# Biases of the output projection behind their own weights, attention scores in native float32, and a new order

## The chip, the core and the metric

The program runs on one core of a Trainium2 chip. The core has five engines with instruction queues of their own: TensorE (PE in the profile; its weight loads, PEld, are listed apart), VectorE (DVE), ScalarE (ACT), GpSimd (POOL) and SyncE (SP), which here only issues transfers. They work at the same time and meet at semaphores. The metric is the device time of one execution in microseconds.

## The reference, cut to what matters

```python
h = rmsnorm(coords[token_ids] @ proj_w.T) * norm_w               # 16 x 256 tokens, D = 192
z = layernorm(h)
q, k, v = z @ Wq.T + bq, z @ Wk.T + bk, z @ Wv.T + bv
y = softmax(q @ k.T / sqrt(192)) @ v                             # per sequence of 256
h = h + y.transpose(0, 2, 1).reshape(B, S, D) @ Wc.T + bc
z = layernorm(h)
# 8 experts, the two best of each token by sigmoid(z @ router_w.T) + balance_bias, and a shared one
h = h + square(relu(z @ w_fc_sh)) @ w_proj_sh + sum_over_2(share * (square(relu(z @ w1[e])) @ w2[e]))
```

The output is h, float32, for 4096 tokens.

## The kernel before

**Groups.** The 4096 tokens are worked in eight groups of 512 (`STEPS`), two sequences each. For a group: GpSimd gathers rows of `coords` (`gather`, L557, four indirect transfers). PE transposes them (L1261, slot GT), Scalar copies them, and PE multiplies them with the projection (`embed`, L1273, slot E). Scalar sums squares (L709), Vector weighs the result into `Fw` (L895) and takes statistics. GpSimd raises to the power -1/2 (`ln` and `rms`, L603, L596). Vector and Scalar normalize into `xn` (L934, L718) and PE transposes that (L1284, slot XT).

**Products of the attention.** The operands are split in two float32r parts, a high one by Scalar and a low one by Vector: `X0h`, `X0l`, and `X1`, which holds both parts of the last 64 features. `qk(g, c)` (L1290, slots QK) makes Q and K in three blocks c of five products, of 512 columns each. Blocks 0 and 1 are the first 128 features of Q and K, block 2 the last 64 of both. Two banks, `A`, take them in turn, so block 2 waits for what block 0 left to be read. `qk_hi` (Scalar, L735 to L739) copies a block with its bias to float32r, and `qk_lo` (Vector, L953 to L958) writes what the rounding left. `value` (slots V) makes V. `scores(g, c)` (slots S) makes the scores of sequence c: for each of its two blocks of 128 queries `split5` issues five products of 256 columns into bank `B[c]`. Vector finds the maxima (L963), Scalar takes exponents (L750), PE transposes (slots PT) and attends (L1343, slots Y), Scalar scales Y (L764), and PE multiplies it with the output weights `WC` (`out_rows`, L1354, slots WC).

**The residual.** The reference transposes y and reads it again in rows. So the bias of V reaches the output as a pattern that is the same for all groups. `biases()` (PE, slot CB) makes it once by `out_rows` from rows that Vector spread (`spread`, slot YB), and Vector adds bc and stores it in `CB` (L981). GpSimd's `base(g)` scales `Fw` by the first norm's scale (L584) and adds `CB` (L587). Vector's `residual` adds the attention's output (L987).

**Experts.** After the second layernorm PE transposes (slot ZT), makes the shared expert (SU, SD) and the router's logits (RT), and ranks the tokens in their experts (L1395, slot RANK) from marks that Vector's `route` makes. GpSimd writes each token twice into the table `dispatched` (L634, eight indirect transfers). From there SP loads tiles of 128 rows of one expert. They are worked in 40 units of up to two tiles, and a unit has four steps on PE, TX, TU, TT and TD: turn the rows (L1433), multiply up (L1455 and L1457), turn, multiply down, with Scalar's and Vector's copies between. GpSimd scatters the results to `routed` (L656). At the end SP fetches `routed`, Vector adds it (L1161, L1166), and SP stores.

**What sets the order.** Each engine has its order written out in the table `AT`: a slot number for each step and group. An engine works its steps by rising slot. The slots of one engine say nothing of another engine's time. `JOBS` says which pair of PSUM banks each step takes, and in which order. GpSimd's slots GATHER of group 1 are 5 to 8, all ahead of its first `ln`.

**The start.** SP issues the loads in a fixed order: token ids, projection, Q/K and V weights, biases, the four pieces of `WC`, the router's and the shared expert's first weights, then four large pieces, the expert weights `W0` and `W1` (2.6 MB). The pieces of `WC` and all that comes behind them, 13 transfers, count on one semaphore, `s_raw[3]`. `biases()` is in slot 0 of PE and waits for all 13, as `shared_up` does in group 0.

```python
                pe.wait_ge(s_bv, 1)
                pe.wait_ge(s_raw[3], 16 * 13)
                for c in range(2):
                    out_rows(c).then_inc(s_bias, 1)
```

## Time and profile before

| | |
|---|---|
| device time, median of 3 runs | 432.29 us (430.24 to 433.96) |
| the profiled execution | 434.71 us, its span 432.9 us |
| PE busy | 353.3 us, 82% |
| Vector busy | 270.6 us, 63% |
| GpSimd busy | 248.1 us, 57% |
| Scalar busy | 179.5 us, 41% |
| granted clock of PE, mean | 0.958 |

```profile
PE   0033878989987999999989999999999997899850
POOL 7604841658748556837737574716654765666381
PEclk9997699989999989999999999999999999999995
DMA  5870100101112213301201211211231433443994
```

Each digit is the busy share of a fortieth of the span, 10.8 us, in tenths. PEclk is the clock that PE was granted, in tenths of its full speed. All times below are in us from the start of the span. The span is that of the profiled execution, whose own time is a little longer. Starts and lengths of matmuls overlap, since they are pipelined. A product in float32 (not float32r) is two instructions in the trace, each with a weight load of its own.

### The profile page before, as it was taken

The page shows a single profiled execution, that of the slowest core. Times are in us where ns is not written, and L with a number is a line of the kernel's source. Part 1 is how long each engine was busy: PE and PEld are TensorE (multiplying, and loading weights), DVE is VectorE, ACT ScalarE, POOL GpSimd, SP SyncE. Part 2 cuts the span into 40 slices and gives each one's busy share as a digit, 9 for nine tenths or more (in the row PEclk, how much of TensorE's full clock was granted, in tenths as well). Part 3 has the DMA queues.
Part 4 walks back from the last instruction along what each step waited for, and adds up shares of the span by engine and source line. Part 5 has one row for each costly group of instructions (what it writes and reads, how often), then busy time and mean ns, then how long its engine had stood idle before and what let it go on. Part 6 is the DMA issues. An engine that isn't in the chain of part 4 may idle for free.

```text
span 432.9 us, 7494 instructions
## 1 busy us (share of the span) xinstructions
PE 353.3 (82%) x2176; PEld 315.8 (73%) x2176; DVE 270.6 (63%) x847; ACT 179.5 (41%) x429; POOL 248.1 (57%) x302
## 2 busy tenths in 40 slices
PE   0033878989987999999989999999999997899850
PEld 0033667777775798888789888889979997899740
DVE  2204655878997886788787779577466332232772
ACT  2002575646535636644662664453432322323210
POOL 7604841658748556837737574716654765666381
PEclk9997699989999989999999999999999999999995
DMA  5870100101112213301201211211231433443994
GB/s 109 197 172 6 16 5 1 14 12 64 12 37 66 61 47 92 67 13 65 80 24 66 65 56 36 66 47 57 75 106 61 120 113 93 120 119 105 364 377 149
DMA packets 30952, 36.29 MB, mean 84 GB/s; under 512 B 7080, under 2 KB 25419, under 8 KB 30913
## 3 DMA queue, kind: packets, MB, share of 16 engines
q1 hardware_dynamic: 23072, 22.10, 18.0%
q0 software_dynamic: 7840, 13.72, 11.1%
q8 instruction: 19, 0.31, 0.3%
q14 instruction: 21, 0.16, 0.1%
HBM read 19.10 MB, written 18.06 MB: 86 GB/s over the span
## 4 chain that ended last, share of the span: by engine, by line
PE 38%; DVE 18%; DMA 10%; issue 10%; POOL 8%; SPq 8%; ACT 7%; POOLq 0%; DVEq 0%; ACTq 0%
POOL dispatched L634 5%; PE B L1354 5%; DMA W<-in_w_down 3%; PE F L1455 3%; PE F L1457 3%; SPq L499 3%; DMA routed<-HY,IDW 2%; SPq L500 2%; PE B L1343 2%; PE F L1433 2%; PE F L1413 2%; PE F L1414 2%; PE A L1455 2%; DVE mx L963 1%; ACT xn L718 1%
## 5 line engine op out<-in xcount | busy, mean ns | idle before, releaser
L634 POOL DMA_INDIRECT dispatched<-ZD,IDX x64 | 62.6, 978 | 70.2 <-DVE ZD L1070 36.9
L1354 PE MATMUL B<-WC,Y 128*128 128x192 f32 x144 | 30.3, 367 | 29.9 <-DMA W<-in_w_down 29.1
L656 POOL DMA_INDIRECT routed<-HY,XG x40 | 40.3, 1008 | 20.8 <-issue 13.0
L1354 PEld LDWEIGHTS B<-WC,Y 128*128 128x128 f32 x144 | 27.5, 217 | 30.6 <-issue 29.1
L1455 PE MATMUL F<-W,XT 128*128 x184 | 46.3, 334 | 2.2 <-ACT XT L814 1.7
L557 POOL DMA_INDIRECT G<-in_coords,rows x32 | 31.4, 982 | 25.3 <-PE F L1261 16.5
L1457 PE MATMUL F<-W,XT 128*128 x184 | 45.3, 328 | 0.0
L656 POOL DMA_INDIRECT routed<-HY,IDW x30 | 30.4, 1013 | 10.6 <-issue 8.5
L1455 PEld LDWEIGHTS F<-W,XT 128*128 128x128 f32 x184 | 32.3, 193 | 4.5 <-issue 4.0
L1457 PEld LDWEIGHTS F<-W,XT 128*128 128x128 f32 x184 | 32.7, 192 | 0.0
L814 ACT ACTIVATE XT<-F 128x512 f32<-128x512 f32 x24 | 14.1, 595 | 36.5 <-PE F L1433 36.5
L1343 PE MATMUL B<-V,PT 128*128 128x192 f32 x128 | 25.4, 351 | 0.4 <-ACT PT L756 0.4
L1343 PEld LDWEIGHTS B<-V,PT 128*128 128x128 f32 x128 | 22.6, 205 | 1.4 <-ACT PT L756 1.4
L1150 DVE TENSOR_TENSOR HY<-F,XG 128x384 f32<-128x384 f32 x20 | 11.0, 554 | 14.9 <-PE F L1457 14.8
L809 ACT ACTIVATE XT<-F 128x512 f32<-128x512 f32 x24 | 13.9, 596 | 15.3 <-PE F L1433 15.2
L750 ACT ACTIVATE Pr<-B,nb 128x256 f32<-128x256 f32 x32 | 14.9, 471 | 12.7 <-DVE nb L965 12.6
L1455 PE MATMUL A<-W,XT 128*128 x72 | 18.0, 332 | 0.7 <-ACT XT L809 0.4
L1143 DVE TENSOR_SCALAR HY<-F 128x384 f32<-128x384 f32 (+1 forms) x22 | 11.8, 535 | 10.8 <-PE F L1457 10.6
L1457 PE MATMUL A<-W,XT 128*128 x72 | 17.6, 326 | 0.0
L612 POOL TENSOR_TENSOR s<-mm,nhalf 128x4 f32<-128x4 f32 x8 | 8.4, 1052 | 14.9 <-DVE mm L919 14.8
L699 ACT ACTIVATE GTs<-F 128x256 f32<-128x256 f32 x8 | 3.0, 373 | 33.2 <-PE F L1261 33.2
L814 ACT ACTIVATE XT<-A 128x512 f32<-128x512 f32 x9 | 5.4, 598 | 26.3 <-PE A L1433 26.3
(274 smaller groups left out, 1072.3 us busy)
## 6 DMA issues: line engine op xcount, KB each, us to landing
XG<-dispatched SPq DMA_DIRECT2D x70, 97.0 KB, 2.0
out_y<-ACC SPq DMA_DIRECT2D x7, 384.0 KB, 5.1
Fw<-routed SPq DMA_DIRECT2D x4, 384.0 KB, 6.1
Pr<-routed SPq DMA_DIRECT2D x3, 384.0 KB, 5.2
PT<-routed SPq DMA_DIRECT2D x3, 384.0 KB, 5.7
V<-routed SPq DMA_DIRECT2D x3, 384.0 KB, 5.0
Y<-routed SPq DMA_DIRECT2D x3, 384.0 KB, 5.9
dispatched<-ZD,IDX POOLq DMA_INDIRECT x64, 2.4
```

Of the source, the lines that this page charges most:

```text
L499: row = sp.value_load(SEL[0:1, w, 0, k + t:k + t + 1], min_val=0, max_val=JUNK)
L557: pool.indirect_dma_start(out=G[g % 2][:, r, :], out_offset=None, in_=coords, in_offset=bass.IndirectOffsetOnAxis(ap=rows[:, g, r:r + 1], ...
L634: pool.indirect_dma_start(out=disp, out_offset=bass.IndirectOffsetOnAxis(ap=IDX[g % 2][:, c, r:r + 1], axis=0), in_=ZD[g % 2][:, c, r, :], ...
L656: pool.indirect_dma_start(out=routed, out_offset=bass.IndirectOffsetOnAxis(ap=to, axis=0), in_=HY[ring][:, t, :], in_offset=None, bounds_c ...
L750: last = act.activation(Pr[:, c, q, :], B[c][:, q * SEQ:(q + 1) * SEQ], ACT.Exp, bias=nb[:, c, q:q + 1], scale=SCALE, accum_out=rs[:, c, q ...
L809: act.activation(XT[k][:, :], PAIRS[k][0][:, :], ACT.Copy).then_inc(s_tread[k], 1)
L814: act.activation(XT[k][:, :], PAIRS[k][0][:, :], ACT.Square).then_inc(s_tread[k], 1)
L1143: dve.tensor_scalar(HY[SLOT[u]][:, 0:m, :], two(PAIRS[k][1])[:, 0:m, :], 0.0, None, ALU.max).then_inc(s_mread[k], 1)
L1343: last = pe.matmul(dst, PT[:, c, kt, qs], V[:, v, :], start=kt == 0, stop=kt == QT - 1, skip_group_check=True)
L1354: last = pe.matmul(dst, y, WC[:, wu, :], start=n == 0, stop=n == 1, skip_group_check=True)
L1455: pe.matmul(dst, src[:, t * P:(t + 1) * P], W0f[:, bass.ds(at, D)], start=True, stop=False, skip_group_check=True)
L1457: last = pe.matmul(dst, src[:, (2 + t) * P:(3 + t) * P], W1f[:, bass.ds(at, D)], start=False, stop=True, skip_group_check=True)
```

## The change

- **biases.** The four pieces of `WC` get a semaphore of their own, `s_wcl`, and `biases()` waits for that. `s_raw[3]` now counts 9 transfers. On PE `biases()` moves behind the transposes and the embedding of group 0 (slot 2); on Vector `bias_rows` moves from slot 2 to slot 6, behind group 0's weighing and statistics, and `tables` goes ahead of `spread`.
- **scores.** Scalar copies Q and K once, in float32 with the bias: `Q0`, `K0`, `Q1`, `K1` (`qk_copy`). `qk_lo` goes. Of the last 64 features, K's go to partitions 0 to 63 of `K1`, whose other partitions are zero; `Q1` takes block 2 whole, Q's in partitions 0 to 63 and K's, which meet the zeros, behind them. So block 2 needs two copies in place of three. `scores` has two native float32 products per block of queries in place of the five of `split5`. Q, K and V themselves are made as before.
- **base.** The residual's base moves off GpSimd: Scalar scales `Fw` in four instructions (`base_scale`), and Vector adds `CB` (`base_add`).
- **order.** `AT` and `JOBS` are written anew for all engines but SP.

```diff
--- before.py
+++ after.py
@@ -54,120 +54,116 @@
 
 AT = {
     "pe": {
-        "CB": 0,
-        "GT": (1, 4, 24, 42, 66, 98, 131, 160),
-        "E": (2, 5, 25, 43, 68, 100, 133, 164),
-        "XT": (3, 13, 37, 55, 78, 115, 142, 176),
+        "GT": (0, 4, 23, 44, 68, 93, 117, 143),
+        "E": (1, 5, 26, 46, 70, 95, 120, 146),
+        "CB": 2,
+        "XT": (3, 15, 35, 57, 82, 108, 134, 160),
         "QK": (
-            (6, 18, 44, 64, 91, 119, 158, 190),
-            (7, 19, 45, 65, 93, 120, 159, 192),
-            (8, 22, 47, 67, 95, 127, 162, 195),
+            (6, 18, 41, 62, 87, 113, 139, 165),
+            (7, 21, 43, 65, 89, 115, 141, 167),
+            (8, 22, 45, 66, 91, 118, 144, 169),
         ),
...
-        "V": ((9, 23, 48, 69, 97, 130, 166, 196), (11, 28, 53, 72, 105, 136, 170, 201)),
-        "S": ((10, 26, 52, 71, 102, 134, 168, 200), (12, 29, 54, 76, 107, 140, 174, 202)),
...
-        "Y": ((16, 35, 60, 80, 113, 144, 178, 207), (17, 36, 61, 84, 114, 149, 182, 208)),
-        "WC": ((20, 39, 62, 86, 118, 152, 184, 211), (21, 40, 63, 88, 121, 155, 185, 215)),
...
-        "TX": (83, 90, 99, 122, 123, 147, 148, 161, 181, 187, 209, 210, 218, 222, 224, 235, 236, 245, 246, 247,
...
+        "V": ((9, 24, 48, 67, 94, 128, 154, 171), (12, 28, 55, 78, 103, 129, 155, 179)),
+        "S": ((10, 25, 49, 69, 97, 122, 148, 173), (11, 29, 54, 72, 102, 127, 153, 178)),
...
+        "Y": ((16, 36, 59, 80, 106, 132, 158, 182), (17, 37, 61, 81, 107, 133, 159, 183)),
+        "WC": ((19, 39, 63, 84, 110, 136, 162, 186), (20, 40, 64, 85, 111, 137, 163, 194)),
...
+        "TX": (86, 112, 138, 164, 184, 188, 189, 197, 201, 207, 208, 220, 221, 222, 233, 234, 235, 245, 246, 250,
...
     "act": {
...
+        "BASE": (7, 15, 44, 65, 92, 117, 140, 166),
...
+        "Y": ((23, 45, 71, 93, 119, 145, 171, 192), (24, 46, 72, 94, 120, 146, 172, 193)),
...
     "dve": {
...
+        "BASE": (12, 19, 40, 64, 89, 115, 139, 165),
...
@@ -245,7 +241,8 @@
-        Q0h, Q0l, Q1, K0h, K0l, K1h, K1l = [sb(s, [P, GT], f32r) for s in ("Q0h", "Q0l", "Q1", "K0h", "K0l", "K1h", "K1l")]
+        Q0, Q1, K0, K1 = [sb(s, [P, GT]) for s in ("Q0", "Q1", "K0", "K1")]
@@ -465,10 +463,10 @@
-            sp.dma_start(WC[:, 0, :], w_c[0:P, :]).then_inc(s_raw[3], 16)
...
+            sp.dma_start(WC[:, 0, :], w_c[0:P, :]).then_inc(s_wcl, 16)
...
@@ -575,20 +573,9 @@
-            def base(g):
-                pool.wait_ge(s_xn, g + 1)
-                pool.wait_ge(s_xna, g + 1)
-                pool.wait_ge(s_sr, 2 * g + 2)
-                if g == 0:
-                    pool.wait_ge(s_cb, 2)
-                pool.tensor_tensor(Fw[g % 2][:, :, :], Fw[g % 2][:, :, :], sr1[g % 2][:, :].unsqueeze(2).to_broadcast([P, TR, D]),
-                                   ALU.mult).then_inc(s_base, 1)
-                pool.wait_ge(s_base, 2 * g + 1)
-                pool.tensor_tensor(Fw[g % 2][:, :, :], Fw[g % 2][:, :, :], CB[:, :, :], ALU.add).then_inc(s_base, 1)
-
             def rms(g):
                 if g >= 2:
-                    pool.wait_ge(s_base, 2 * g - 2)
+                    pool.wait_ge(s_bsc, g - 1)
...
@@ -719,6 +704,14 @@
+            def base_scale(g):
+                act.wait_ge(s_xn, g + 1)
+                act.wait_ge(s_xna, g + 1)
+                act.wait_ge(s_sr, 2 * g + 2)
+                for r in range(TR):
+                    last = act.activation(Fw[g % 2][:, r, :], Fw[g % 2][:, r, :], ACT.Identity, scale=sr1[g % 2][:, r:r + 1])
+                last.then_inc(s_bsc, 1)
@@ -729,14 +722,13 @@
-            def qk_hi(g, c):
+            def qk_copy(g, c):
                 act.wait_ge(s_qk, 3 * g + c + 1)
                 if c < 2:
-                    act.activation((Q0h, K0h)[c][:, :], A[1 - c][:, :], ACT.Identity, bias=bqk[:, c:c + 1]).then_inc(s_qkh, 1)
+                    act.activation((Q0, K0)[c][:, :], A[1 - c][:, :], ACT.Identity, bias=bqk[:, c:c + 1]).then_inc(s_qkc, 1)
                 else:
-                    act.activation(K1h[0:KD, :], A[1][KD:P, :], ACT.Identity, bias=bqk[KD:P, 2:3])
-                    act.activation(K1h[KD:P, :], A[1][KD:P, :], ACT.Identity, bias=bqk[KD:P, 2:3])
-                    act.activation(Q1[0:KD, :], A[1][0:KD, :], ACT.Identity, bias=bqk[0:KD, 2:3]).then_inc(s_qkh, 1)
+                    act.activation(K1[0:KD, :], A[1][KD:P, :], ACT.Identity, bias=bqk[KD:P, 2:3])
+                    act.activation(Q1[:, :], A[1][:, :], ACT.Identity, bias=bqk[:, 2:3]).then_inc(s_qkc, 1)
...
@@ -857,7 +851,7 @@
-            dve.memset(K1l[KD:P, :].bitcast(f32), 0.0).then_inc(s_ones, 1)
+            dve.memset(K1[KD:P, :], 0.0).then_inc(s_ones, 1)
@@ -947,17 +941,6 @@
-            def qk_lo(g, c):
-                dve.wait_ge(s_qkh, 3 * g + c + 1)
-                if c < 2:
-                    dve.scalar_tensor_tensor((Q0l, K0l)[c][:, :], A[1 - c][:, :], bqk[:, c:c + 1],
-                                             (Q0h, K0h)[c][:, :].bitcast(f32), ALU.add, ALU.subtract).then_inc(s_qkl, 1)
-                else:
-                    dve.scalar_tensor_tensor(K1l[0:KD, :], A[1][KD:P, :], bqk[KD:P, 2:3], K1h[KD:P, :].bitcast(f32),
-                                             ALU.add, ALU.subtract)
-                    dve.scalar_tensor_tensor(Q1[KD:P, :], A[1][0:KD, :], bqk[0:KD, 2:3], Q1[0:KD, :].bitcast(f32),
-                                             ALU.add, ALU.subtract).then_inc(s_qkl, 1)
...
@@ -981,9 +964,15 @@
+            def base_add(g):
+                dve.wait_ge(s_bsc, g + 1)
+                if g == 0:
+                    dve.wait_ge(s_cb, 2)
+                dve.tensor_tensor(Fw[g % 2][:, :, :], Fw[g % 2][:, :, :], CB[:, :, :], ALU.add).then_inc(s_base, 1)
...
-                dve.wait_ge(s_base, 2 * g + 2)
+                dve.wait_ge(s_base, g + 1)
...
@@ -1293,7 +1282,7 @@
                 if c == 2:
-                    pe.wait_ge(s_qkl, 3 * g + 1)
+                    pe.wait_ge(s_qkc, 3 * g + 1)
...
@@ -1305,7 +1294,7 @@
-                pe.wait_ge(s_qkl, 3 * g + 2 + c)
+                pe.wait_ge(s_qkc, 3 * g + 2 + c)
@@ -1313,7 +1302,7 @@
             def scores(g, c):
-                pe.wait_ge(s_qkl, 3 * g + 3)
+                pe.wait_ge(s_qkc, 3 * g + 3)
...
@@ -1321,8 +1310,9 @@
                 for q in range(QT):
-                    last = split5(B[c][:, q * SEQ:(q + 1) * SEQ], Q0h[:, qs], Q0l[:, qs], Q1[:, qs], K0h[:, ks],
-                                  K0l[:, ks], K1h[:, ks], K1l[:, ks], True)
+                    dst = B[c][:, q * SEQ:(q + 1) * SEQ]
+                    pe.matmul(dst, Q0[:, qs], K0[:, ks], start=True, stop=False, skip_group_check=True)
+                    last = pe.matmul(dst, Q1[:, qs], K1[:, ks], start=False, stop=True, skip_group_check=True)
@@ -1358,7 +1348,7 @@
                 pe.wait_ge(s_bv, 1)
-                pe.wait_ge(s_raw[3], 16 * 13)
+                pe.wait_ge(s_wcl, 16 * 4)
...
@@ -1405,7 +1395,7 @@
                 if g == 0:
                     pe.wait_ge(s_wz, 4)
-                    pe.wait_ge(s_raw[3], 16 * 13)
+                    pe.wait_ge(s_raw[3], 16 * 9)
```

## Rows read from the trace of the kernel before

**Rows 1.** The page's table of engines: busy us, share of the span, instructions

```profile
PE 353.3 (82%) x2176; PEld 315.8 (73%) x2176; DVE 270.6 (63%) x847; ACT 179.5 (41%) x429; POOL 248.1 (57%) x302
```

**Rows 2.** PE by stretch: us, busy us (instructions), granted clock, DMA share, GB/s

```profile
47.60:272.90 225.30, 206.09 (x1247) 0.97 0.17 43
...
272.90:417.70 144.80, 136.35 (x888) 1.00 0.40 125
```

**Rows 3.** PE's waits: engine, tile, line <- releaser: us in total, times, longest

```profile
PE B L1354 <- DMA W<-in_w_down: 29.1, 1, 29.1
...
PE F L1395 <- DVE M L1048: 6.5, 5, 2.0
...
PE B L1224 <- DVE Q L958: 4.1, 3, 1.9
...
PE A L1299 <- DVE Q0l L953: 1.1, 1, 1.1
```

**Rows 4.** Timeline of the start: start us, us, engine, line, operation

```profile
8.38 0.94 POOL L557 DMA_INDIRECT G<-in_coords,rows  x1 [0.31 <-issue]
...
9.66 0.60 SPq L471 DMA_DIRECT2D WC<-in_w_c  x1
...
17.85 0.94 POOL L557 DMA_INDIRECT G<-in_coords,rows  x1 [0.30 <-issue]
...
29.12 5.46 PE L1354 MATMUL B<-WC,Y 128*128 128x192 f32 x16 [29.12 <-DMA W<-in_w_down]
...
34.37 0.62 PE L1261 MATMUL F<-ident,G 128*128 128x128 f32 x2
...
36.60 0.56 DVE L895 TENSOR_TENSOR Fw<-F,normw 128x384 f32<-128x384 f32 x1 [1.42 <-PE F L1273]
```

**Rows 5.** Landings of the gathers issued at 8.38 us, then at 17.85 us

```profile
DMA to landing us min/median/max: 3.8/3.8/3.8
...
DMA to landing us min/median/max: 10.7/10.7/10.7
```

**Rows 6.** Timeline, from the first normalizing to the first Q/K product

```profile
41.04 0.86 DVE L934 TENSOR_SCALAR xn<-Fw,mm,sscl 128x192 f32<-128x192 f32 x3 [1.17 <-POOL sscl L603]
...
45.24 1.65 PE L1273 MATMUL F<-PJ,GTs 64*128 64x192 f32 x8 [0.56 <-ACT GTs L699]
...
47.66 0.76 PE L1299 MATMUL A<-X0h,QK0h 128*128 128x512 f32 x1 [0.77 <-DVE X L946]
```

**Rows 7.** Timeline of PE, scores of one half, second to tenth product and the next

```profile
111.02 0.28 PE L1225 MATMUL B<-K0l,Q0h 128*128 128x256 f32 x1
...
112.09 0.25 PE L1224 MATMUL A<-WV0h,X0h 128*128 128x192 f32 x1
```

**Rows 8.** Pieces of the chain that ended last: start us, us, engine, line

```profile
82.12 0.86 PE F L1414 x2
...
158.43 1.30 PE B L1354 x8
...
170.54 0.88 ACT ZD L773 x2
...
233.56 0.87 PE F L1433 x8
```

**Rows 9.** Groups by line and shape on Vector and GpSimd: busy us, mean ns, idle before

```profile
L953 DVE SCALAR_TENSOR_TENSOR Q0l<-A,bqk,Q0h 128x512 fp32r<-128x512 f32 x8 | 6.0, 747 | 5.0 <-ACT Q0h L735 5.0
...
L1161 DVE TENSOR_TENSOR ACC<-ACC,V 128x768 f32<-128x768 f32 x3 | 2.9, 951 | 5.9 <-DMA V<-routed 5.9
...
L587 POOL TENSOR_TENSOR Fw<-Fw,CB 128x768 f32<-128x768 f32 x8 | 14.5, 1815 | 0.6
```

**Rows 10.** Timeline of GpSimd near the end, one scatter

```profile
418.85 0.97 POOL L656 DMA_INDIRECT routed<-HY,IDW  x1 [0.31 <-issue]
```

**Rows 11.** PE between three groups' first Q/K products, columns as in 2

```profile
66.50:101.40 34.90, 30.48 (x181) 0.95 0.07 16
...
101.40:127.90 26.50, 23.64 (x143) 1.00 0.14 32
```

More of the change, by code:

```diff
@@ L144 @@
         "GATHER": (
[4 rows of a table removed]
[4 rows of a table added]
         ),
         "PRO": 4,
[L151 to L157 removed]
[8 rows of a table removed]
[L166 to L170 removed]
+        "LN": (9, 21, 29, 37, 60, 76, 92, 106),
+        "NUM": (10, 16, 48, 64, 82, 96, 110, 122),
+        "RMS": (15, 22, 30, 40, 61, 79, 93, 107),
+        "LN2": (23, 31, 53, 69, 86, 100, 114, 130),
+        "DBL": (26, 33, 55, 72, 90, 104, 119, 133),
+        "DISP": (
[8 rows of a table added]
+        ),
+        "SCAT": (73, 91, 105, 118, 129, 131, 132, 135, 136, 138, 139, 140, 142, 145, 147, 148, 149, 152, 154, 156,
+            158, 162, 165, 167, 169, 171, 173, 175, 179, 182, 184, 187, 189, 190, 191, 192, 193, 194, 195, 196),
+        "MSK": (-1, -1, -1, -1, -1, -1, -1, -1, -1, -1, -1, -1, -1, -1, -1, -1, -1, -1, -1, -1, 151, 153, 155, 157,
+            159, 164, 163, 168, 170, 172, 174, 176, 177, 178, 180, 181, 183, 185, 186, 188),
     },
@@ L373, in tower_kernel @@
         s_cb = sem("bias_rows_copied")
-        s_base = sem("first_residual_scaled")
+        s_bsc = sem("first_residual_scaled")
+        s_base = sem("bias_rows_added")
+        s_wcl = sem("output_weights_loaded")
         s_s = sem("pe_scores_made")
@@ L669, in _ @@
                         ln(g)
-                    if now == W["BASE"][g]:
-                        base(g)
                     if now == W["NUM"][g]:
@@ L822, in _ @@
                         normed(g)
+                    if now == W["BASE"][g]:
+                        base_scale(g)
                     if now == W["XN2"][g]:
@@ L836, in _ @@
                         if now == W["QK"][c][g]:
[L837 removed]
+                            qk_copy(g, c)
                     for c in range(2):
@@ L1178, in _ @@
                         normed(g)
+                    if now == W["BASE"][g]:
+                        base_add(g)
                     if now == W["XN2"][g]:
@@ L1189, in _ @@
                     for c in range(3):
-                        if now == W["QK"][c][g]:
-                            qk_lo(g, c)
                         if now == W["ROUTE"][c][g]:
```

52 lines of the change are left out of this document (21 added, 31 removed), and 130 rows, old and new, of tables (AT, JOBS).

## Prediction

> **What bounds the kernel now.** First the page's table of engines [rows 1]: TensorE (PE) is busy 82% of the span, and no other engine over 63%. So I read PE's time by stretch [rows 2]. From the first Q/K product at 47.6 us to the last product at 417.7 it works 206.09 + 136.35 = 342.4 of 370.1 us and idles 27.7. Ahead of it lie 47.6 us in which it can have done little, behind it 432.9 - 417.7 = 15.2 us in which the last tiles are scattered, fetched, added and stored. The list of PE's waits [rows 3] names the largest gap: 29.1 us in front of L1354, put down to a transfer of w_down. That is `biases()`, first in PE's order, which waits for 13 transfers on one semaphore. The timeline of the start [rows 4] shows how little of that it needs: its own four transfers are issued by 10.3 us and the last gather of group 0 by 9.4, and all other work of PE stands in line behind it. In the long stretch PE is 93% busy: there a microsecond of PE work costs a microsecond, and another engine's work costs only where PE waits for it.
>
> **The start.** Two edits go together: L1354 waits for its own four transfers, and PE's order begins with group 0's transposes and embedding. The last gather of group 0 is issued at 8.38 and lands 3.8 us later [rows 4, 5], at 12.2. From the transposes at 34.37 to Vector's first use of the embedding at 36.60 took 2.2 us [rows 4], so that comes at 14.4. The last of L1354's weights, issued at 9.66, is there by 13.5 at the gather's 3.8 us. L1354 runs from 14.5 in its present 5.5 us [rows 4] to 20.0. Vector's last add of it (0.56, its size being that of Vector's first use of the embedding) now stands ahead of its part of the normalizing, which begins near 20.6, where it began at 41.04 [rows 6]. From there to the first Q/K product took 47.66 - 41.04 = 6.6 us: 27.2.
>
> But the new order has group 1's transposes (slot 4) and embedding (slot 5) ahead of the first Q/K product (slot 6), as the old one had, and they need group 1's gathers. GpSimd's order up to these is untouched: the last is issued at 17.85, in the middle of the big weight transfers, and took 10.7 us to land where group 0's took 3.8 [rows 4, 5]. It lands at 28.55. Then transposes of 0.62 [rows 4], 0.56 for the copy, and the embedding's 1.65 [rows 6]: the first Q/K product starts near **31.5 instead of 47.66**, a gain of 16.1 us, and the gather's landing takes the place of the biases' wait. Had it landed in 3.8 us, 21.7, the product would start at 27.2 and the sum below would be 4.3 us less. The Trainium skill (DMA: Bandwidth & Descriptors, "Queues, rings and completion order") says that each DMA engine takes its queue rows in turn, packet by packet, and by that a gather should not sit out the other queue's weights, nearer to the 4.3 us less. The trace's 10.7 us speaks against counting on it.
>
> **Scores.** Per group and half, ten float32r products of 256 columns become four native ones, each two instructions. Nine of the old take 112.09 - 111.02 = 1.07 us [rows 7], ten 1.19. A native pair takes 0.86 us at 512 columns, and at 192 columns 1.30 / 4 = 0.325 [rows 8]; 256 columns lie between, by columns at 0.43. Four are 1.71 us. So +0.52 us, 16 times: **+8.3 us** of PE, all on its path. Ends: at the price of 192 columns 4 x 0.325 = 1.30, +1.8 us in all; at that of 512 columns 3.44, +36. Both pairs come to 1.7 ns per column, which excludes the far end: a straight line between them gives 0.43 too. I take 8.3 and keep 1.8 and, at 0.45 a pair, 10 for the range. The Trainium skill (TensorE: Matmul & The Clock Gate, "Back-to-back issue gap") gives columns / 2.4 + 2.5 ns from one product to the next, 109 ns for 256; by it the old ten are 1.09 us, and at the same 1.71 for the new four the edit costs 10 us. The trace has 119 ns, which I take.
>
> **What leaves the split.** Vector loses four instructions per group of 0.75 us [rows 9], 24 us in all; Scalar one of its three copies of the last part. Of this only what PE waits for counts: it waited for the lower halves of Q for 4.1 + 1.1 us [rows 3], **-5.2 us**. The rest is slack.
>
> **The residual's base.** GpSimd's two passes, the longer 1.81 us [rows 9], become four Scalar instructions over 192 elements (a pair takes 0.88 from one start to the next [rows 8], so some 1.75 for four) and one Vector add of 768 elements, 0.95 [rows 9], less than a third of the 3.0 that Vector is rid of per group. Queued behind them are, on Scalar, the copies of Q (group 0) and the turned probabilities and Y (BASE of groups 4 and 5 in slots 92 and 117, Y and PT of groups 3 and 4 in 93 and 118); on Vector, which waits for Scalar here, `locate` and the split of X. I cost it at nothing, hidden by PE's products for the neighbouring group; if that cover is gone it is at most 1.75 x 8 = 14 us. The other end is a gain: GpSimd's norm scales no longer queue behind the two passes.
>
> **The new order.** Ahead of the last group's first Q/K product the old order starts ten units of tiles (slots below 190), the new one four (below 165). A unit is sixteen instructions, 2 x 1.30 us, and two turns of 0.44 [rows 8], 3.5 us: six units, 21 us of PE, move behind it. That costs nothing as long as PE stays fed. Behind it, it should: a unit needs 3.5 us of PE, and of GpSimd two scatters of 0.97 + 0.31 us [rows 10].
>
> **Sum.** First Q/K product 31.5; PE's work 342.4 + 8.3 = 350.7; idle 27.7 - 5.2 = 22.5; end 15.2. Span 419.9. The profiled execution's time, 434.7, stands 1.8 over its span and 2.4 over the median of the runs shown, 432.3; so 0.6 below the span: 419.3, **419 us**.
>
> **Rivals.**
> 1. *The groups' own chain sets the pace, and the tiles moved out leave holes.* From one group's first Q/K product to the next the old kernel takes 34.9, then 26.5 us, in two stretches without tiles, with PE busy in 54.1 of 61.4 [rows 11]. My sum needs a mean of (225.3 - 21 + 7.3 - 5.2) / 7 = 29.5 [rows 2]. Behind the seventh interval are 144.8 + 21 + 1 = 166.8 us. The time is 31.5 + 7p + 166.8 + 15.2 - 0.6 = 212.9 + 7p: no gain at p = 31.3, slower by 1% from p = 32.0, and 457 us at the slower stretch's 34.9. For it: these two average 30.7, with 3.6 idle each. Against: 26.5 was possible, and the chain is now shorter by two Vector steps of 0.75 and a Scalar copy per group. 0.07, slower.
> 2. *The base delays what PE waits for on Scalar*, by its full 14 us: 433. For it: the order puts it directly ahead of copies that PE needs. Against: Scalar is busy in 41% of the span [rows 1], and PE has another group's products in between. 0.10, no change.
> 3. *The start gains nothing*: something else that the first product needs is held until the big weights are in and beyond, as group 1's gathers would be if they took 16 us longer. 432.3 + 8.3 - 5.2 = 435. Against: they had landed at 28.55. 0.04, no change.
> 4. *The rests shrink more.* PE's wait for the routing's marks (6.5 us [rows 3]) and other small ones go too, since Vector and GpSimd are relieved, or the gather lands early: the 22.5 halve to 11 or so. 408. 0.19, faster.
>
> **Chances.** The forecast 0.60, its own range 413 to 425 (scores from +1.8 to +10, the gather up to 4.3 early). Faster by over 1%, about what this kernel's timing tells from no change (under 428): 0.60 + 0.19 = 0.79. Within 1%: 0.10 + 0.04 = 0.14. Slower: 0.07. The range goes from rival 4 to rival 2, 408 to 433, and leaves out rivals 1 and 3.
>
> **What will show it.** Group 0's transposes near 12 us and L1354's first block near 14.5. The first Q/K product at 31 to 32, PE idle ahead of it until group 1's gathers have landed; at 27 the gather was early, at 36 or later my start is wrong. A native pair of the scores at 0.43 us and PE busy near 361 us. No wait of the scores on Vector. PE idle 16 to 28 us from the first Q/K product to the last product. The seven intervals at 29 to 30 us in the mean; above 32 rival 1 holds. PE waiting for Y with Scalar's scaling of the base ahead of it would be rival 2. Behind the last product still some 15 us; a longer end would be a cause that I have not seen.

## The result, and the profile after

| | before | after |
|---|---|---|
| device time, median | 432.58 us (430.24 to 433.96) | 396.13 us (395.12 to 397.16) |
| ratio to before | | 0.9163, 95% interval 0.9114 to 0.9212 |
| span of the profiled execution | 432.9 us | 395.4 us |

I had forecast 419, with 408 and 433 as the ends. The sign was right, the size was not: the gain is 36 us where I had 13.

The page of the kernel after, its table of engines (busy us, share of the span, instructions) and three of its rows by fortieths of the span, here 9.9 us each:

```profile
PE 352.4 (89%) x2144; PEld 313.8 (79%) x2144; DVE 241.3 (61%) x823; ACT 183.3 (46%) x453; POOL 221.5 (56%) x286
...
PE   0639999999999999999999999999998998999740
...
PEclk9977999999999999999999999999999999999985
DMA  5798000021113223210111111242143434444994
```

Against [rows 1]: PE has as much work as before, not 8.3 us more, and Vector has 29.3 us less. I had counted 24 less for the split and 7.6 more for the base, so 16.4 less. That leaves 12.9 us of Vector's time that no step of mine explains. It is the thread to the cause.

PE by stretch, cut at the first Q/K product, at that of the last group, and at the last product (columns as in [rows 2]):

```profile
0.00:29.40 29.40, 9.10 (x42) 7.01 (x42) 13.97 (x45) 9.42 (x25) 22.61 (x48) 0.91 0.81 163
29.40:213.30 183.90, 182.04 (x1069) 156.67 (x1067) 138.62 (x534) 118.61 (x320) 95.60 (x117) 0.99 0.20 42
213.30:380.60 167.30, 160.31 (x1033) 149.52 (x1032) 83.50 (x237) 55.29 (x108) 98.70 (x119) 1.00 0.40 122
380.60:395.40 14.80, 0.91 (x4) 0.62 (x4) 5.25 (x8) 0.00 (x0) 4.55 (x4) 0.56 0.60 225
```

My sum had 31.5, 206.4 (seven intervals of 29.5), 166.8 and 15.2 for these four, and the trace has 29.4, 183.9, 167.3 and 14.8. So 22.5 of the 24.5 us that the span lies below my 419.9 are in the second stretch. PE idles there 1.9 us where I had left 14.0, and works 182.0 us where I had 192.4.

PE's waits (as [rows 3]: in total, times, longest):

```profile
PE F L1250 <- DMA G<-in_coords,rows: 16.5, 2, 12.5
PE A L1273 <- ACT xn L703: 2.6, 1, 2.6
PE F L1423 <- DMA XG<-dispatched: 2.1, 3, 1.0
```

The biases' 29.1 us, the routing's marks (6.5) and the lower halves of Q (4.1 + 1.1) are gone from the list. What is left of size belongs to the start. Its timeline (start us, us, engine, line, operation, idle before it and releaser):

```profile
12.50 0.66 PE L1250 MATMUL F<-ident,G 128*128 128x128 f32 x2 [12.50 <-DMA G<-in_coords,rows]
...
15.31 3.73 PE L1344 MATMUL B<-WC,Y 128*128 128x192 f32 x16
...
17.88 0.95 POOL L555 DMA_INDIRECT G<-in_coords,rows  x1 [0.30 <-issue]
...
20.00 0.86 DVE L928 TENSOR_SCALAR xn<-Fw,mm,sscl 128x192 f32<-128x192 f32 x3 [0.23 <-POOL sscl L590]
...
26.56 0.69 PE L1250 MATMUL F<-ident,G 128*128 128x128 f32 x2 [4.03 <-DMA G<-in_coords,rows]
...
27.82 1.65 PE L1262 MATMUL F<-PJ,GTs 64*128 64x192 f32 x8 [0.56 <-ACT GTs L684]
...
29.40 0.79 PE L1288 MATMUL A<-X0h,QK0h 128*128 128x512 f32 x1
```

These answer to [rows 4, 6]. The start went as I had put it: group 0 at 12.5, the biases right behind it, and then PE stands until the last gather of group 1 has landed, 8.6 us after its issue (10.7 before).

The scores of one block of queries pair by pair, from the timeline:

```profile
60.34 0.59 PE L1314 MATMUL B<-K,Q 128*128 128x256 f32 x2
...
60.77 0.59 PE L1315 MATMUL B<-K,Q 128*128 128x256 f32 x2
```

From one pair to the next 0.43 us, the price that I had drawn between the two rows of [rows 8].

### The profile page after: what moved, and what is told of

Same layout as the page of the kernel before. It is cut to its first block, busy times and chain, and to the rows that moved or that the text cites. A ratio compares the mean times of both kernels' runs of the same rounds, so it can differ in the third digit from the quotient of the medians.

```text
span 395.4 us, 7413 instructions
## 1 busy us (share of the span) xinstructions
PE 352.4 (89%) x2144; PEld 313.8 (79%) x2144; DVE 241.3 (61%) x823; ACT 183.3 (46%) x453; POOL 221.5 (56%) x286
## 4 chain that ended last, share of the span: by engine, by line
PE 63%; DMA 12%; issue 7%; SPq 6%; POOL 5%; ACT 3%; DVE 2%; POOLq 1%; DVEq 0%
PE B L1344 5%; PE B L1333 5%; DMA routed<-HY,IDW 4%; PE B L1314 4%; PE B L1315 3%; PE F L1445 3%; PE F L1403 3%; PE F L1404 3%; PE F L1447 3%; SPq L497 3%; PE F L1414 3%; PE F L1415 3%; SPq L498 3%; POOL routed L643 2%; PE F L1423 2%
## 5 line engine op out<-in xcount | busy, mean ns | idle before, releaser
L621 POOL DMA_INDIRECT dispatched<-ZD,IDX x64 | 63.9, 999 | 54.4 <-DVE ZD L1059 37.8
L643 POOL DMA_INDIRECT routed<-HY,IDW x30 | 30.4, 1015 | 12.5 <-issue 10.9
L555 POOL DMA_INDIRECT G<-in_coords,rows x32 | 31.5, 983 | 10.0 <-issue 7.2
L1445 PEld LDWEIGHTS F<-W,XT 128*128 128x128 f32 x184 | 31.7, 190 | 2.8 <-issue 1.0
L1447 PEld LDWEIGHTS F<-W,XT 128*128 128x128 f32 x184 | 32.4, 190 | 0.0
L1344 PE MATMUL B<-WC,Y 128*128 128x192 f32 x144 | 26.4, 337 | 0.0
L1344 PEld LDWEIGHTS B<-WC,Y 128*128 128x128 f32 x144 | 24.3, 196 | 0.6 <-issue 0.4
L1333 PE MATMUL B<-V,PT 128*128 128x192 f32 x128 | 22.4, 327 | 0.0
L1333 PEld LDWEIGHTS B<-V,PT 128*128 128x128 f32 x128 | 20.6, 190 | 0.1
L1445 PE MATMUL A<-W,XT 128*128 x80 | 19.8, 330 | 0.3 <-ACT XT L801 0.3
L1314 PE MATMUL B<-K,Q 128*128 128x256 f32 x64 | 19.4, 385 | 0.7 <-ACT Q L731 0.7
L1447 PE MATMUL A<-W,XT 128*128 x80 | 19.5, 326 | 0.0
L1315 PE MATMUL B<-K,Q 128*128 128x256 f32 x64 | 19.0, 379 | 0.0
L1132 DVE TENSOR_SCALAR HY<-F 128x384 f32<-128x384 f32 (+1 forms) x22 | 11.8, 537 | 10.9 <-PE F L1447 10.7
L1250 PE MATMUL F<-ident,G 128*128 128x128 f32 x16 | 3.6, 315 | 16.5 <-DMA G<-in_coords,rows 16.5
```

Of the source, the lines that this page charges most:

```text
L555: pool.indirect_dma_start(out=G[g % 2][:, r, :], out_offset=None, in_=coords, in_offset=bass.IndirectOffsetOnAxis(ap=rows[:, g, r:r + 1], ...
L621: pool.indirect_dma_start(out=disp, out_offset=bass.IndirectOffsetOnAxis(ap=IDX[g % 2][:, c, r:r + 1], axis=0), in_=ZD[g % 2][:, c, r, :], ...
L643: pool.indirect_dma_start(out=routed, out_offset=bass.IndirectOffsetOnAxis(ap=to, axis=0), in_=HY[ring][:, t, :], in_offset=None, bounds_c ...
L1314: pe.matmul(dst, Q0[:, qs], K0[:, ks], start=True, stop=False, skip_group_check=True)
L1315: last = pe.matmul(dst, Q1[:, qs], K1[:, ks], start=False, stop=True, skip_group_check=True)
L1333: last = pe.matmul(dst, PT[:, c, kt, qs], V[:, v, :], start=kt == 0, stop=kt == QT - 1, skip_group_check=True)
```

## Experiments

### Each part alone, on the old order

**bias_only** is the kernel before with the biases' semaphore and `biases()` moved behind the embedding of group 0. **scores_only** has the native scores alone, **base_only** the residual's base on Scalar and Vector alone. **old_order** has all three, and the old order with only the steps moved that these edits need.

```diff
 # bias_only
-                pe.wait_ge(s_raw[3], 16 * 13)
+                pe.wait_ge(s_wcl, 16 * 4)
 # scores_only
-                    last = split5(B[c][:, q * SEQ:(q + 1) * SEQ], Q0h[:, qs], Q0l[:, qs], ...
+                    pe.matmul(dst, Q0[:, qs], K0[:, ks], start=True, stop=False, skip_group_check=True)
+                    last = pe.matmul(dst, Q1[:, qs], K1[:, ks], start=False, stop=True, skip_group_check=True)
 # base_only
-            def base(g):                 # GpSimd
+            def base_scale(g):           # Scalar, ahead of the group's first copy of Q
+            def base_add(g):             # Vector, ahead of the group's first maxima
```

> The kernel before with one part of the change: the biases' block waits for its own four transfers and stands behind group 0's embedding on PE, and Vector's add of it behind group 0's statistics. Order, scores and base as before. By the forecast's term the first Q/K product starts at 29 to 32 us in place of 47.7 and all behind it moves with it: 414 to 417 us. Rival: the gain is given back later, because other engines or transfers set the pace of the middle: above 425.

> The kernel before with native float32 scores alone (one copy of Q and K by Scalar, nothing on Vector), its order otherwise as it was. By the forecast +8.3 us of PE less 5.2 us of waits: 435 to 436. Rival, that the excess of the whole change over the forecast (23 us) comes from the shorter chain of Q and K, which closes other rests of PE too and with them its stretches at the low clock: 425 or less.

> The kernel before with the residual's base moved from GpSimd to Scalar (ahead of the group's first copy of Q) and Vector (ahead of the group's first maxima), nothing else. By the forecast no change: 431 to 434. Rival A, GpSimd was in PE's way and its relief closes rests: 427 or less. Rival B, Scalar's four instructions stand in PE's way: up to 446.

> All three edits (biases, scores, base) in the order of before, with only the steps moved that the edits need. Theory 1, the new order closes PE's rests: this one stays near the forecast's sum without it, 415 to 420, and the order is worth 20 us more. Theory 2, the edits themselves do it by a shorter chain and a relieved GpSimd: 402 or less, and the order is worth little.

| kernel | us | ratio, 95% interval | against before |
|---|---|---|---|
| before, in these runs | 431.72 | | |
| bias_only | 417.84 | 0.9685 [0.9642, 0.9729] | -13.9 |
| scores_only | 430.32 | 0.9969 [0.9927, 1.0011] | -1.4 |
| base_only | 422.32 | 0.9791 [0.9747, 0.9836] | -9.4 |
| old_order | 403.01 | 0.9323 [0.9274, 0.9372] | -28.7 |

The biases gave 13.9 us, a little less than the 16.1 that I had said. The scores cost nothing, where I had +3.1 (8.3 less 5.2); even the upper end of the interval, 1.0011, leaves no room for that. The base gave 9.4 us, where I had zero. All three together gave 4.0 more than their sum of 24.7, which intervals of some 2 us to either side for each hardly tell from none, and the new order gave the rest: 0.9163 against 0.9323 is 6.9 us, and the intervals lie apart.

### Each part undone, on the new order

**bias_back** puts the biases first again with the wait for everything that was loaded. **base_back** puts the base back on GpSimd, behind the group's `rms`. **split_back** brings the split scores back, with Vector's subtractions put into an order that was written without them.

> The changed kernel with its biases' block waiting for all 13 transfers again and first on PE and in front of the weighing on Vector. Alone, in the old kernel, that part was worth 13.9 us. By the same shift of the first Q/K product (some 18 us, 29.4 to 47.7): 412 to 414. If less, 408 or under, the start's gain is partly given back later in the changed kernel too.

> The changed kernel with the base back on GpSimd, behind each group's first norm scale, everything else as changed. Taken alone the move made the old kernel faster by 9.4 us (422.3 against 431.7). Theory, GpSimd's 3.3 us per group lie between steps that PE waits for: 403 to 408. Rival, the new order has enough cover and only the old one suffered: 398 or less.

> The changed kernel with scores from split float32r parts again: Scalar's three copies, Vector's four subtractions per group, ten products per half. By PE's work alone 8.3 us less than the changed kernel's 396.1: 388. Taken alone in the old order the native scores gained 1.4 us, within its interval; by that, chain and Vector's time repay PE's: 396 to 400. If the new order has come to rest on the lighter Vector: above 402.

Measured: bias_back 411.71 us (0.952 [0.9459, 0.9581]), base_back 406.11 (0.9398 [0.9337, 0.9458]), split_back 451.65 (1.044 [1.037, 1.0511]); the kernel after stands at 0.9163 x 432.26 = 396.1 in these runs. So the biases' wait is worth 15.6 us here and the base 10.0, each of about the size that it had on the old order. split_back, at 55 us, missed everything that was expected of it. PE's waits in it:

```profile
PE B L1200 <- DVE Q L926: 25.4, 8, 4.6
...
PE A L1275 <- DVE Q0l L921: 9.4, 3, 5.1
PE F L1409 <- DVE HY L1117: 9.3, 6, 2.0
```

Once per group PE stands for the lower half of Q. The clock comes on top: from the first Q/K product to the last product PE was granted 1.2 GHz for 54.6 us in all, in the kernel after for 4.8, and half of the difference, 25 us, is the most that this can cost. So this order leaves no room for three more Vector steps between Q and the scores. It doesn't price the scores, since I placed the steps by one guess, and a better place wasn't tried.

**bias_base** has the first and the third edit on the old order, with the split scores, so that against old_order it prices the scores beside the others.

> The kernel before with the biases' and the base's edits, scores split as before, old order. Against all three edits in the old order, 403.0 us, it gives what the native scores are worth beside the others. By the forecast's sizes the native scores cost 3.1 us: 400. By the run with the scores alone (1.4 us faster, within its interval): 402 to 408. The sum of the two parts alone, 13.9 and 9.4 off 432: 408.5; well below that, 402 or less, the parts help each other.

It took 408.14 us (0.9411 [0.9342, 0.9479]), near the sum of its parts. Against old_order's 0.9323 the native scores are worth 3.8 us there, but the intervals overlap: a gain beside the others lies at the edge of the noise, and a cost of the 3.1 us that I had put is excluded.

### Why the base is worth ten microseconds

In the trace of before, two small instructions of Vector stand for as long as GpSimd's two passes run (timeline of Vector and GpSimd, kernel before):

```profile
113.66 2.03 DVE L965 TENSOR_SCALAR nb<-mx 128x2 f32<-128x2 f32 x1
114.18 1.48 POOL L584 TENSOR_TENSOR Fw<-Fw,sr 128x768 f32<-128x768 f32 x1
...
115.74 1.81 POOL L587 TENSOR_TENSOR Fw<-Fw,CB 128x768 f32<-128x768 f32 x1
115.82 1.78 DVE L1039 TENSOR_TENSOR rt<-rt,rm 128x32 f32<-128x32 f32 x1
```

L965 scales two numbers per partition. It starts at 113.66 and ends at 115.69, 0.03 us behind the end of the pass at 115.66; L1039 ends at 117.60, the pass at 117.55. Such instructions take 0.17 and 0.19 us elsewhere in this trace. Scalar's exponents waited 1.85 us for the first of them. Summed over the trace, Vector's instructions under these two passes ran 16.1 us longer than the shortest of their own line.

Not all of Vector is held. In the four traces that have such passes (before, base_back and, below, base_wide and pool_wide) 70 Vector instructions began under a pass, more than 0.05 us behind its start and 0.4 us ahead of its end. All 50 that add, multiply or compare between SBUF tiles (all but one `tensor_scalar` or `tensor_tensor`) were held; the 20 others, reductions, reciprocals, statistics and those that read PSUM, took their normal time. The reciprocal at L1031 takes 0.35 us under a pass and elsewhere.

So there are three accounts of base_only's gain: Vector no longer held up, GpSimd's queue shorter (so its powers and scatters come earlier), or the end of Fw's chain. Two kernels on base_only tell them apart. Both add work that adds nothing to the result: **base_wide** two passes of the same shapes per group on an unused tile (3.3 us), **base_narrow** three powers of 4 elements per partition (3.0 us in its trace).

```diff
 # base_only with, behind GpSimd's rms(g):
+                pool.tensor_tensor(JK[:, :, :], JK[:, :, :], sr1[g % 2]..., ALU.mult)    # base_wide
+                pool.tensor_tensor(JK[:, :, :], JK[:, :, :], CB[:, :, :], ALU.add)       # base_wide
+                for i in range(3):                                                       # base_narrow
+                    last = pool.tensor_tensor(JK[:, i, :], JK[:, 3, :], nhalf[:, :], ALU.pow)
```

> Old order, base moved to Scalar and Vector (alone 422.3 us), and three powers of 4 elements more per group on GpSimd, 3.2 us of its queue that do not hold Vector up. If the old order's 9.4 us came from Vector standing still under the wide passes: 421 to 424. If they came from GpSimd's queue: 429 to 433.

> The same with two wide two-input passes per group of the old base's size on a tile that nobody reads. If Vector standing still is the cause: 429 to 433, and Vector's small instructions of 1 to 2 us are back. If it is who waits for the base: 421 to 424.

base_narrow took 424.58 us (0.9783 [0.9723, 0.9842]), the same as base_only's 0.9791. base_wide took 434.67 (1.0027 [0.9992, 1.0062]): the whole gain is gone. The tables of engines, base_narrow first:

```profile
PE 351.6 (83%) x2176; PEld 316.0 (74%) x2176; DVE 261.8 (62%) x855; ACT 189.7 (45%) x461; POOL 247.5 (58%) x311
```

```profile
PE 354.3 (82%) x2176; PEld 315.8 (73%) x2176; DVE 276.4 (64%) x855; ACT 189.2 (44%) x461; POOL 253.6 (59%) x303
```

Vector executes the same 855 instructions in both and needs 14.6 us more in the second. One line of Vector, grouped (busy us, mean ns, idle before), in base_narrow and then in base_wide:

```profile
L1015 DVE TENSOR_SCALAR rt<-rt 128x32 f32<-128x32 f32 x8 | 1.5, 186 | 4.1 <-ACT rt L770 3.9
```

```profile
L1019 DVE TENSOR_SCALAR rt<-rt 128x32 f32<-128x32 f32 x8 | 7.4, 930 | 3.1 <-ACT rt L774 3.0
```

The same instruction, five times as long in the mean. PE's wait for the routing's marks, 6.5 us before and gone from the lists of base_only and base_narrow, is back in base_wide:

```profile
PE F L1386 <- DVE M L1037: 6.8, 5, 2.1
```

That settles it for the old order: it is neither the queue nor the chain of `Fw`, which base_wide leaves as short as base_only has it, but Vector held up by GpSimd's wide passes. Nor is it PE's clock, of which more below: base_narrow has four stretches of 3.4 us at 1.2 GHz in its middle, one more than before, and keeps the gain.

The Trainium skill (SBUF — State Buffer, "SBUF: two separate sides") says that the two engines share a pair of ports. An instruction of GpSimd, or one of Vector that runs in a two-port mode or has two inputs in SBUF (the latter only against an instruction of GpSimd that reads SBUF), gets the pair whole if it starts first, and the other engine's blocks. The traces agree on the end, the short held instructions ending within 0.06 us of the pass, and on reductions and reads of PSUM going free. On two points they don't. By its record L965 begins 0.52 us ahead of the pass that it is held to the end of. And the powers of 4 elements, which read SBUF too, hold nothing: 58 Vector instructions began under one in base_narrow, 28 of them `tensor_tensor` and `tensor_scalar` of the routing, and none was more than 0.06 us longer than its shortest.

On the new order the same two additions were made, as **pool_wide** and **pool_narrow**.

> The changed kernel, with two more passes per group on GpSimd of the size and inputs of the old base, behind the norm scales, on a tile that nobody reads. Base itself stays on Scalar and Vector. Theory, Vector's instructions stand while such a pass runs: as with the base back on GpSimd, 403 to 408, and in the trace single small instructions of Vector of 1 to 2 us that end with the pass. Rival, it was the base's own chain (who waits for the result): 396 to 398.

> The changed kernel with three powers of 4 elements per partition more per group on GpSimd at the same place, some 3.2 us of its queue, on a tile that nobody reads. Theory, what hurt was GpSimd's wide two-input passes holding Vector up: 396 to 399. Rival, it was the 3.3 us in GpSimd's queue, with norm scales and gathers behind: 403 or more.

pool_wide took 404.90 us (0.9384 [0.9304, 0.9464]), pool_narrow 403.80 (0.933 [0.9269, 0.9392]). Here the narrow work costs as well, 7.5 us at 0.9163 x 432.45 = 396.3, and I had expected next to nothing. It loses it at one place, group 3 to group 4. PE's stretch between these groups' first Q/K products, pool_narrow and then after:

```profile
97.45:132.29 34.84, 30.24 (x171) 25.85 (x171) 23.22 (x97) 17.84 (x48) 23.92 (x29) 0.95 0.19 49
```

```profile
97.63:126.88 29.25, 28.79 (x172) 24.62 (x170) 22.52 (x94) 18.17 (x49) 18.55 (x24) 1.00 0.22 57
```

GpSimd is 5.4 us busier in that stretch, which is also longer, and the list of waits has one new row of size. Vector's second normalizing, for which PE waits, stands for GpSimd's power (timelines, pool_narrow and then after):

```profile
PE F L1348 <- DVE ZD L973: 3.3, 1, 3.3
```

```profile
110.10 0.70 DVE L973 TENSOR_SCALAR ZD<-ACC,mm,s 128x192 f32<-128x192 f32 x2 [5.68 <-POOL s L574]
```

```profile
106.06 0.70 DVE L990 TENSOR_SCALAR ZD<-ACC,mm,s 128x192 f32<-128x192 f32 x2 [1.53 <-POOL s L599]
```

So the new order, in which PE idles for only 1.9 us of 184, has a place where GpSimd's queue matters, and the old one did not show such a place. For base_back the traces tell most of the rest. In the six other intervals between the groups' first Q/K products, taken together, pool_narrow is 0.2 us shorter than the kernel after, but pool_wide is 5.8 us longer and base_back 5.3; at the place of the queue they are 5.6, 2.0 and 2.1 us longer. And PE waits for the exponents, which wait for L965's instruction, in both wide kernels (base_back, then pool_wide), and only for 0.8 us in pool_narrow and 0.5 in the kernel after:

```profile
PE B L1285 <- ACT Pr L715: 4.7, 5, 1.6
```

```profile
PE B L1309 <- ACT Pr L729: 4.4, 5, 1.6
```

So by these single traces 5.3 of the 7.4 us by which base_back's middle is longer go with the hold, and of the other 2.1 I can't say which of the two they are.

### The clock

Before had three stretches of 3.4 us in its middle at a granted clock of 0.50 (1.2 GHz instead of 2.4), the kernel after has none there. By stretch, kernel before:

```profile
92.90:96.30 3.40, 3.40 (x13) 3.40 (x12) 2.43 (x10) 0.00 (x0) 1.60 (x2) 0.50 0.07 23
154.30:157.70 3.40, 3.40 (x13) 3.40 (x12) 2.95 (x20) 1.02 (x3) 2.03 (x2) 0.50 0.10 34
226.00:229.40 3.40, 3.40 (x15) 3.40 (x14) 2.99 (x22) 1.41 (x3) 1.48 (x2) 0.50 0.06 21
```

PE works through all of them at half speed, so they hold 10.2 / 2 = 5.1 us more work than at the full clock. Each begins 1.2 to 2.5 us behind a wait of PE for the routing's marks (1.0 to 1.95 us, before the products of L1395 at 91.73, 151.85 and 224.23). **keep_clock** is the kernel before with eight turns of the identity ahead of each such wait, whose result nobody reads, so that PE has work in it.

> The kernel before with eight turns of the identity by PE into a bank that is overwritten next, in front of each group's wait for the routing's marks; they add nothing to the result. They cost 0.87 us each time that PE would not have waited. Theory, three of PE's four stretches at the low granted clock in the middle follow rests at that place: the stretches go, 5 us of PE's busy time with them, 427 to 430. Rival, the clock falls for other reasons: 432 to 438, and the stretches are still there.

It took 434.81 us (1.0046 [1.0011, 1.0081]), and the low stretches were still there, at other places (56.5 to 59.9, 138.5 to 141.9, 363.7 to 367.1 and 418.3 to 421.8). Two of the three waits in question are gone, the third is 1.0 us instead of 1.95. So these waits alone don't bring the stretches on. But the new places are 1.0 to 1.7 us behind other waits of PE, of 1.6 to 3.2 us, for the lower half of Q and for copies and rows of tiles. Between the first Q/K product and the last product the kernel before has twelve waits of 0.9 us or more, three of them with a low stretch behind; the kernel after has two, with none behind. That fits waits of PE as what the low clock follows, whatever they are for, but most such waits have none behind them, and no run here shows what decides. The 5.1 us are measured; why the stretches are gone in the kernel after stays open so far.

### What holds the start now

Three versions of the kernel after bring group 1's gathers forward. **gather_early** issues them before GpSimd's zero fills. **vector_fill** also gives the fills to Vector. **weights_later** does both, lets SP wait for these gathers before it issues the four large pieces, and puts Vector's reading of the biases behind its normalizing of group 0.

```diff
 # gather_early
-            for r in range(TR):
-                gather(0, r)
+            for g in range(2):
+                for r in range(TR):
+                    gather(g, r)
 # vector_fill: also
-            pool.memset(W1[0:DR, :, :, :], 0.0).then_inc(s_wz, 1)
+            dve.memset(W1[0:DR, :, :, :], 0.0).then_inc(s_wv, 1)
 # weights_later: also
+            sp.wait_ge(s_gath[1], 64)
             for u, wd in enumerate((w_up, w_down)):
```

> The changed kernel with group 1's four gathers issued directly behind group 0's, ahead of GpSimd's fills, and nothing else. They land before the big weight transfers fill the queues, near 17 us; the first Q/K product then waits for the split of X alone and starts near 25.5 in place of 29.4: 391 to 393. Rival, what stands behind the fills (the empty rows that SP stores, the lower weights) or group 1's own steps, now ahead of group 0's on some engine, take it back: 395 to 397.

> The changed kernel with group 1's gathers early, and the two fills of zeros, which stood ahead of them on GpSimd and held Vector up for 3 us, now on Vector itself, in the rest it has from 11 to 15 us. In the run with the gathers alone moved early, the fill then stood ahead of the first weighing and the first Q/K product came at 29.0 instead of 29.4. With the fill out of the way: first Q/K product at 25 to 26, 391 to 393. Rival, another thing holds it at 28 or later: 394 to 397.

> The changed kernel with group 1's gathers issued right behind group 0's, GpSimd's zero fills moved to Vector, SP's four large weight transfers issued only once group 1's gathers have landed, and Vector's reading of the biases' rows moved behind its normalizing of group 0. Theory 1: what holds the first Q/K product is that the last gather of group 1 shares the DMA engines with the large weights (issued at 14.45 it still landed 11.9 us later; beside nothing group 0's took under 4). Then the gathers land near 18.3 us, the first Q/K product starts at 25.5 us (27 at worst) instead of 29.4, and the time is 391.5 to 393.5 us. Theory 2: the later weights, or the wait on SP in front of them, hold something behind it and give the gain back: 395 to 397 us.

| | us | ratio | last gather issued, landed after | first Q/K product |
|---|---|---|---|---|
| after | 396.13 | 0.9163 [0.9114, 0.9212] | 17.88, 8.6 | 29.40 |
| gather_early | 394.95 | 0.9133 [0.9064, 0.9202] | 13.75, 10.6 | 29.00 |
| vector_fill | 395.20 | 0.9106 [0.9053, 0.9158] | 14.45, 11.9 | 29.20 |
| weights_later | 392.44 | 0.9079 [0.9052, 0.9106] | 14.28, 4.1 | 26.66 |

The first two gained nothing clear of noise: their intervals overlap that of the kernel after. In gather_early the fill ran into Vector's spreading of the biases' rows, which is the same hold again, with an instruction of GpSimd that only writes (timeline of gather_early):

```profile
15.64 3.00 POOL L543 MEMSET W<- 64x3456 f32 x1
15.72 3.61 DVE L929 COPY Y<-ACC 128x192 f32<-128x192 f32 x3
...
19.38 4.32 PE L1315 MATMUL B<-WC,Y 128*128 128x192 f32 x16 [3.81 <-DVE Y L929]
```

The row of 3.61 us is three copies; the first took 3.00 us and ended 0.08 behind the fill, where one takes 0.31 elsewhere.

In vector_fill that is gone, and the gather, issued 3.4 us earlier, still landed when it had before. What holds it is the large pieces beside it: with these kept back (and with them the nine small stores that SP issues next) it lands in 4.1 us. In weights_later (timeline):

```profile
14.28 0.94 POOL L527 DMA_INDIRECT G<-in_coords,rows  x1 [0.30 <-issue]
...
18.39 0.38 SPq L450 DMA_DIRECT2D W<-in_w_up  x1
...
22.85 0.63 PE L1247 MATMUL A<-ident,xn 128*128 128x128 f32 x4 [1.10 <-ACT xn L674]
...
23.53 0.38 PE L1224 MATMUL F<-ident,G 128*128 128x128 f32 x2
...
26.66 0.48 PE L1262 MATMUL A<-X0h,QK0h 128*128 128x512 f32 x1
```

Now it is group 0's own chain that PE waits for, not the gather. The product came at 26.66, not at my 25.5, since Scalar copies group 1's turned rows only behind its copies of group 0's X; group 1's embedding waited 1.9 us for that. PE's clock helped: in the kernel after it is at 1.2 GHz from 23.9 to 34.2 us, behind a wait of 2.6 us that ends at 21.7, here it is at full from 21.0 us on, and the first group's interval is 16.8 us where it was 17.4. The time is what its first theory had asked for. This is the fastest version of all: its interval ends at 0.9106, below the lower end of that of the kernel after, 0.9114.

## Why the prediction was wrong, step by step

**The residual's base: this step failed.** The prediction said: "I cost it at nothing, hidden by PE's products for the neighbouring group", with up to 14 us of loss at one end and, at the other, a gain by a shorter queue of GpSimd. It measured 9.4 us of gain alone and 10.0 undone. The question I had asked was what the two engines that take the work over would pay, and what queues behind it on the one that gives it up. I did not ask what these passes cost Vector while they ran. The rows were there: the mean of a line is the place to see it, since a group of sixteen instructions on 128 x 2 numbers has a mean of 376 ns where the shortest has some 170. Kernel before, groups by line:

```profile
L965 DVE TENSOR_SCALAR nb<-mx 128x2 f32<-128x2 f32 x16 | 6.0, 376 | 0.5
...
L1032 DVE TENSOR_TENSOR rt<-rt,balb 128x32 f32<-128x32 f32 x8 | 5.6, 703 | 0.3
```

and after:

```profile
L948 DVE TENSOR_SCALAR nb<-mx 128x2 f32<-128x2 f32 x16 | 3.4, 213 | 0.5
...
L1021 DVE TENSOR_TENSOR rt<-rt,balb 128x32 f32<-128x32 f32 x8 | 1.6, 200 | 0.3
```

The 16.1 us by which Vector's instructions under the passes ran too long also more than cover the 12.9 us of Vector's time that my count of instructions left over. And these lines stand on paths that PE waits for, the exponents and the routing's marks: the 6.5 us of waiting for marks are gone in base_only too, and back in base_wide.

**The new order.** I had it cost and give nothing. It gives 6.9 us (old_order to after). Against old_order, cut at the same products, the start is 32.0 - 29.4 = 2.6 us shorter. The middle is 212.3 against 183.9, and with the 21 us of tiles that the new order moves out of it 191.3 against 183.9, so 7.4 shorter. What lies behind is 158.0 + 21 = 179.0 against 182.1, so 3.1 longer. Part of the start's 2.6 us may be how fast the gather lands: with the biases moved the first Q/K product lies at 30.9, 31.3 and 32.0 us in three traces on the old order, and between 29.4 and 30.4 in five on the new. I took PE's idle time of before as a stock that an order leaves as it is; the order is what sets it.

**The scores.** The price of a native pair was right, 0.43 us. What was wrong is that I put it against the waits that the list names for the split, 5.2 us. Measured, the two together are -1.4 us alone and about -3.8 beside the other edits, neither well clear of zero, and not +3.1. PE's work did rise in scores_only, to 358.2 us, 4.9 of my 8.3, with one low stretch of the clock (1.7 us) fewer, so at least 6.6 at the same clock. But the 23 us that Vector lost shorten its other paths too: PE's wait for the routing's marks is 3.8 us there instead of 6.5, a wait that I had left in the idle time.

**The start** was right in its steps and near in its size: -13.9 alone and -15.6 undone, for -16.1. Group 1's gathers were the next wait, as said. The last landed in 8.6 us and not in 10.7, at 26.56 where I had 28.55, and that is 2.0 of the 2.1 us by which 29.4 beats 31.5.

**PE's work.** 342.4 us from the first Q/K product to the last where I had 350.7. Of these 8.3 us 5.1 are the low clock of before's middle, which I had carried over unseen inside the 206.09; the other 3.2 I can't place with certainty. An estimate: a product that nothing follows counts with its whole 0.28 us, one in a row with the 0.12 from start to start, and PE stops 36 times in this part before and 17 times after; 19 stops at 0.16 us are 3.0.

**The rivals.** Rival 1 (the groups' own chain), rival 2 (the base delays Scalar) and rival 3 (the start gains nothing) did not come; PE's scores wait 0.7 us in all for Scalar's copies of Q. Rival 4, "the rests shrink more", had the right direction and the marks' wait among its reasons, with 11 us of idle left. Its 408 was still too slow: from the first Q/K product to the last, PE idles 351.2 - 342.4 = 8.8 us, and the start and the clock came on top. I had given it 0.19, and its number served as the low end of my range. An end taken from one rival alone leaves nothing for two things that go right at once. The forecast's own range of 413 to 425 was mis-added as well: with its ends for the scores (+1.8 to +10) and the gather (4.3 early) 419.3 gives 408.5 to 421.

## What to carry to other kernels

Before you price work that leaves GpSimd, look at what Vector does while it runs: a short instruction whose mean is twice its shortest may be held, and the timeline shows by what. Here the hold cost PE on Vector's paths, and on the old order equal time in GpSimd's queue cost nothing. Where several edits each relieve an engine on the critical path, don't keep the idle time of before as a fixed stock. And where PE waits for a small gather that shares the DMA engines with large loads, try to issue the loads behind it, by a wait if need be: it gained 3.6 us here.

## What the runs showed of the hardware

- GpSimd's passes with two inputs of 128 x 768 float32 (1.48 and 1.81 us) held Vector's additions, products and comparisons between SBUF tiles until they ended (50 of 50), down to those with one input of two elements per partition: 2.03 us instead of 0.17. Reductions, reciprocals, statistics and reads of PSUM went free (20 of 20). A GpSimd fill of 64 x 3456 float32 (3.00 us) held copies too (3.00 us instead of 0.31). Powers of 4 elements, 1.0 us each, held none of 58.
- An indirect gather issued beside 2.6 MB of loads landed in 8.6 to 11.9 us (four traces), with the loads kept back in 4.1. In the prediction the Trainium skill (DMA: Bandwidth & Descriptors, "Queues, rings and completion order") spoke for a gather that does not sit out the other queue. These runs speak against relying on it.
- A native float32 pair of 256 columns takes 0.43 us at the full clock, as a straight line between the pairs of 192 and 512 columns gives.
- Filling the waits with products that nobody needs did not remove PE's stretches at 1.2 GHz, only moved them, behind other waits. In six traces (before, keep_clock, base_only, base_narrow, base_wide, scores_only) each such stretch in the middle begins near the end of a wait of PE of 1.0 to 3.2 us, from 0.1 us ahead of that end to 2.5 us behind it; other waits of that length have none behind them.
